# Two batches of down sums kept in SBUF in the joining phase of a four-block kernel

### Which function is being tuned?

```python
x = x + _layernorm(_L0_attn_ref(_layernorm(x), ...))   # state space model
x = x + _layernorm(_L0_ffn_ref(_layernorm(x), ...))    # mixture of experts, top 2 of 8, and a shared expert
x = x + _layernorm(_L1_attn_ref(_layernorm(x), ...))   # gated delta rule, 16 heads
x = x + _layernorm(_L1_ffn_ref(_layernorm(x), ...))

# in _L0_ffn_ref
act = silu(gu[..., :F]) * gu[..., F:]
y = einsum('tef,te,ehf->th', act, combine, down_weights)
sgu = x @ shared_gate_up.T
sact = silu(sgu[:, :Fs]) * sgu[:, Fs:]
y = y + sact @ shared_down.T

# in _L1_attn_ref
q, k, v = conv(x @ Wq), conv(x @ Wk), conv(x @ Wv)     # causal, 4 taps, then silu
```

### What does the change do?

The two kept batches' sums go to two tiles that are free in this phase, `first.conv` and `first.xs0`, and VectorE reads them there. The stores to DRAM, their semaphores and the reloads of these batches are gone, and so are the waits for them in `load`. `first.xs0` gets its content for the next phase later, once all sums of the experts are done. In ScalarE's list the fifth copy stands behind the first `scale_y`, and the sixth behind the first `scale_x`.

```diff
+        kept_sum = {b: tile for b, tile in zip(KEPT, (first.conv, first.xs0))}
+        shared_sum = lambda b, c: kept_sum[b][:, c, :] if b in KEPT else shared[b][:, c, :]
@@ sync
             def load(b):
-                e.dma_start(shared[b % 2][:, :, :], rows(io["y_shared"], b)).then_inc(shared_loaded[b % 2], 16)
+                if b not in KEPT:
+                    e.dma_start(shared[b][:, :, :], rows(io["y_shared"], b)).then_inc(shared_loaded[b], 16)
...
                 if b + 2 < NB:
-                    e.wait_ge(y_done, TPB * (b + 1))
                     e.wait_ge(x_stored, 16 * (b + 1))
-                    for stored in down_stored:
-                        e.wait_ge(stored, 16 * (b + 1))
                     load(b + 2)
...
                 if b == 1:
...
-                    e.wait_ge(xt_stored, 16 * 2)
-                    e.dma_start(first.xs0[:, :, :], io["xt_d"][0]).then_inc(delta_loaded, 16)
                 if b == 2:
...
+                    e.wait_ge(xt_stored, 16 * 2)
                     e.dma_start(tab["xs1"][:, :, :], io["xt_d"][1]).then_inc(delta_loaded, 16)
+                    e.wait_ge(y_done, TPB * NB)
+                    e.dma_start(first.xs0[:, :, :], io["xt_d"][0]).then_inc(delta_loaded, 16)
...
-            for stored in down_stored:
-                e.wait_ge(stored, 16 * len(downs) // STAGES)
@@ scalar
             def take_down(i):
                 b, c = downs[i]
                 e.wait_ge(down_ready, i + 1)
-                if i >= STAGES:
-                    e.wait_ge(down_stored[i % STAGES], 16 * (i // STAGES))
-                e.activation(first.conv[:, i % STAGES, :], pj[i % PJ][:, :], ACT.Copy).then_inc(down_copied, 1)
-                e.wait_ge(down_copied, i + 1)
-                e.dma_start(rows(io["y_shared"], b)[:, c, :], first.conv[:, i % STAGES, :]).then_inc(down_stored[i % STAGES], 16)
+                e.activation(kept_sum[b][:, c, :], pj[i % PJ][:, :], ACT.Copy).then_inc(down_copied, 1)
...
-            for i in range(5):
+            for i in range(4):
                 take_down(i)
             scale_y(0)
+            take_down(4)
+            scale_x(0)
             take_down(5)
-            scale_x(0)
             take_down(6)
             take_turned(0)
             take_down(7)
@@ vector, sums(b)
-                e.wait_ge(shared_loaded[i], 16 * (b // 2 + 1))
+                if b in KEPT:
+                    e.wait_ge(down_copied, TPB * KEPT.index(b) + TPB)
+                else:
+                    e.wait_ge(shared_loaded[b], 16)
...
-                    e.scalar_tensor_tensor(y[:, c, :], picked[i][0][:, c, :], weight(0, c), shared[i][:, c, :], ALU.mult, ALU.add).then_inc(half_sum, 1)
+                    e.scalar_tensor_tensor(y[:, c, :], picked[i][0][:, c, :], weight(0, c), shared_sum(b, c), ALU.mult, ALU.add).then_inc(half_sum, 1)
```

More of the change, by code:

```diff
@@ L1413, in phase_moe_out @@
     PJ = 3
-    STAGES = 4
     with ExitStack() as st:
@@ L1456, in phase_moe_out @@
         delta_loaded = sem("delta_loaded")
-        down_ready, down_copied, down_stored = sem("down_ready"), sem("down_copied"), [sem(f"down_stored{i}") for i in range(STAGES)]
+        down_ready, down_copied = sem("down_ready"), sem("down_copied")
         downs = [(b, c) for b in KEPT for c in range(TPB)]
+        kept_sum = {b: tile for b, tile in zip(KEPT, (first.conv, first.xs0))}
+        shared_sum = lambda b, c: kept_sum[b][:, c, :] if b in KEPT else shared[b][:, c, :]
         block = st.enter_context(nc.Block())
```

### Where does the old version spend its time?

The page is one execution under the profiler, slowest core; times in us unless marked ns, Lnnn a source line. Parts: engine busy times, 40 slices in busy tenths (PEclk is TensorE's granted clock), DMA queues, the critical chain, the costliest instruction groups (busy, mean ns, idle before and its releaser), DMA issues. The chain is left out here.

```text
span 2799.2 us, 37756 instructions
## 1 busy us (share of the span) xinstructions
PE 2715.9 (97%) x13269; PEld 1518.0 (54%) x13270; DVE 1753.7 (63%) x4341; ACT 1216.7 (43%) x2256; POOL 603.2 (22%) x662
## 2 busy tenths in 40 slices
PE   8999999999999889999999999999999999999998
PEld 3444444445565345666566665666566665664432
DVE  5767763011111376777877778777887778635986
ACT  4646441111211245455655555455654556332243
POOL 1111101401111311133213331233312332120000
PEclk9999999999999989999999999999999999999999
DMA  3101125022114751002110011001110011127313
GB/s 136 51 1 46 34 90 210 27 89 109 61 66 153 292 224 50 16 32 73 65 46 30 33 69 69 32 31 46 69 69 31 32 43 65 61 90 264 117 49 105
DMA packets 78763, 222.12 MB, mean 79 GB/s; under 512 B 12128, under 2 KB 13056, under 8 KB 69504
## 3 DMA queue, kind: packets, MB, share of 16 engines
q1 hardware_dynamic: 59280, 173.71, 17.1%
q0 software_dynamic: 8944, 27.30, 3.0%
q10 hardware_dynamic: 10368, 18.88, 1.8%
HBM read 164.11 MB, written 55.75 MB: 79 GB/s over the span
## 5 line engine op out<-in xcount | busy, mean ns | idle before, releaser
L2558 DVE SCALAR_TENSOR_TENSOR c_conv<-c_ps_pj,c_conv_t,c_conv 128x511 f32<-128x511 f32 (+2 forms) x450 | 336.0, 747 | 33.5 <-ACT c_conv L2377 22.9
L2051 POOL TENSOR_SCALAR c_gate<-c_gate 128x512 f32<-128x512 f32 x64 | 38.0, 622 | 981.8 <-DVE c_block_L L2591 981.8
L2127 PE MATMUL c_ps_pj<-c_xs,c_w_v 128*128 128x512 f32 x480 | 225.8, 593 | 0.0
L2127 PE MATMUL c_ps_pj<-c_xs,c_w_q 128*128 128x512 f32 x360 | 173.0, 610 | 0.0
L2148 PE MATMUL c_ps_pj<-c_w_g,c_xs 128*128 128x512 f32 x384 | 172.7, 592 | 0.0
L2127 PE MATMUL c_ps_pj<-c_xs,c_w_k 128*128 128x512 f32 x360 | 164.4, 593 | 0.0
L2377 ACT ACTIVATE c_conv<-c_ps_pj,c_conv_t 128x512 f32<-128x512 f32 x150 | 116.4, 776 | 48.6 <-issue 27.2
L2440 ACT ACTIVATE c_err<-c_negL 32x128 f32<-32x128 f32 x256 | 78.5, 307 | 135.8 <-DVE c_negL L2624 131.1
L1373 DVE TENSOR_TENSOR x_act<-x_hs,x_ps_u 128x352 f32<-128x352 f32 x36 | 18.8, 521 | 173.8 <-ACT x_hs L1358 173.8
L2588 DVE TENSOR_TENSOR c_block_X<-c_block_X,c_block_t 128x58 f32<-128x58 f32 (+6 forms) x448 | 117.7, 263 | 15.4
L2585 DVE TENSOR_TENSOR c_block_t<-c_block_L,c_block_X 128x58 f32<-128x58 f32 (+6 forms) x448 | 117.5, 262 | 14.9
(11 more groups left out here) (614 smaller groups left out, 6001.1 us busy)
## 6 DMA issues: line engine op xcount, KB each, us to landing
c_xs<-xt_d SPq DMA_DIRECT2D x16, 1024.0 KB, 4.8
c_G<-cum_d SPq DMA_DIRECT2D x16, 1024.0 KB, 4.6
ot_d<-c_oT ACTq DMA_DIRECT2D x64, 256.0 KB, 2.0
b_w_gu<-in_w_gu SPq DMA_DIRECT2D x8, 1408.0 KB, 22.0
y_slots<-x_y SPq DMA_DIRECT2D x36, 256.0 KB, 2.0
d_x<-x SPq DMA_DIRECT2D x32, 256.0 KB
d_switch<-in_switch_w SPq DMA_DIRECT2D x4, 2048.0 KB, 17.3
a_x<-in_x SPq DMA_DIRECT2D x7, 1024.0 KB, 7.4
```

Source lines behind the costliest of these rows:

```text
L2127: mm = e.matmul(bank_of[xb][u][:, :], w["kqv"[u // HG]][:, k, (u % HG) * DH:(u % HG + 1) * DH], xs[xb][:, k, :], start=(k == 0), stop=(k = ...
L2558: e.scalar_tensor_tensor(oc, bank_of[buf][u][:, 0:SEQ - s], conv_t[buf][:, m, h, TAPS - 1 - s:TAPS - s], oc, ALU.mult, ALU.add).then_inc(c ...
```

### How fast was the old version?

| | before |
|---|---|
| median of 3 runs | 2799.01 us (2795.96 to 2800.29) |
| the profiled execution: its time, and its span in the trace | 2800.96 us, 2799.2 us |
| TensorE matmul (PE) busy | 2715.9 us, 97% |
| VectorE (DVE) busy | 1753.7 us, 63% |
| ScalarE (ACT) busy | 1216.7 us, 43% |
| GpSimd (POOL) busy | 603.2 us, 22% |
| mean granted TensorE clock | 0.986 |
| the joining phase | 924 to 1072 us of the span |
| TensorE busy in it | 126.96 of 148 us |

### What happened to the run time?

The edit hardly moved the run time (-0.34%).

The changed kernel takes 2788.72 us (median of 11 runs, 2784.30 to 2793.28) against 2799.01 us (11 runs, 2792.11 to 2802.58): a ratio of 0.9966, 95% interval 0.9956 to 0.9976, or 10.3 us.

What follows compares the result with a forecast made beforehand. No engine is full; the joining phase is a ScalarE, VectorE, TensorE relay with a late first hand-over. The turn 6.2 us earlier plus 3.7 us gave some 10: 2799 - 10 = 2789; predicted 2790 us, between 2785 and 2798.

Steps and rivals of the forecast that it cites:

- the sum of 10 us: Joining phase: turn 6.2 us earlier plus 3.7 us before the first projection, so the end moves some 10 us.
- the only other thing the fifth copy waits for is the store of the first one ... That wait goes: ScalarE's fifth copy in the joining phase: 8.64 us idle put down to the first copy's store, four slots; change removes it.
- The norm: 9.5 us earlier forecast: ScalarE's norm of batch 0: starts near 950.0 instead of 959.55, behind the fourth copy ending at 949.9.
- The doubt: Cause of the 8.64 us before ScalarE's fifth copy: perhaps not the store but, say, instructions late on busy DMA engines.
- its branch: If something other than the store held ScalarE, the wait may stay and the gain shrink to 1 to 6 us.
- The turn: TensorE's turn of the first tile: from 968.4 to 962.2, 6.2 us earlier, limited by its first seven down sums.
- From the turn to the first projection: TensorE stretch of 13.0 us expected to take about 9.3, another 3.7, with ScalarE free and TensorE not idle before.
- All after it is handed on: After the first projection, work passes on in order, so the end moves as much, some 10 us.
- The late reload: Reload of the first activations, for the next phase: lands well before its reader; in the slower case delays it 4 us.

### Why was the prediction right, and which step of it failed?

**The size and the sign were right.** Forecast were 2790 us (2785 to 2798) and a chance of 0.72 for faster by over 0.2%; measured were 2788.72 against 2799.01 us, a ratio of 0.9966 (0.9956 to 0.9976), or 10.3 us. That the sum of 10 us met the median that closely is in part luck: it was worked out from one execution with a late release, and the median came near it because most runs were like that one. On one chip 25 of 33 runs of the kernel before took over 2797 us; on another, where 11 of 23 did, its median was 2796.28 us, and the gain there would probably have been smaller.

**The main cause.** The norm of batch 0 no longer stands behind ScalarE's fifth copy of a down sum, and that copy was held by a release of TensorE, the semaphore by which it says that a sum is done, that arrived late. In the profiled execution of before, the sum's matmuls ended at 951.91 us and the copy started at 958.55, though the norm's means had been ready at 948.43. With ScalarE's list reordered and nothing else changed (the fifth copy behind the first norm, the sixth behind the second), the kernel took 2793.46 against 2799.82 us, a gain of 6.4 us beside the 10.3 of the whole change. Holding back three weight loads and the gathers of batch 2, so that the DMA engines were empty at the end of the fifth and sixth sums, with the old order and all stores, had the release on time in the profiled execution and gave 3.4 us (2792.87 against 2796.28 us, on the chip where 11 of 23 runs of before took over 2797 us; none of its own 12 did).

**The step that failed: "the only other thing the fifth copy waits for is the store of the first one ... That wait goes".** The prediction put the 8.64 us idle ahead of the fifth copy down to the wait for a free slot. The trace shows that wait, as an instruction of its own in ScalarE's queue, over at 950.31, 0.03 us behind the item ahead of it, and the update of TensorE's semaphore at 958.53, 0.02 us ahead of the copy. With eight slots, so that no copy waits for a store, and nothing else changed, the kernel took 2795.83 us, a ratio of 0.9992 (0.9979 to 1.0005), and even in the fastest of its runs the fifth copy was 1.5 us late. That interval alone would allow a gain of 6 us; the trace of before decides. The releaser that the profile names, TensorE, was the right one; the prediction overruled it since the matmuls' recorded end was too early to explain the wait. The sum held all the same, because the norm's new place takes it out from behind that copy whatever holds it.

**The norm: 9.5 us earlier forecast, 11.9 measured.** The forecast kept the fourth copy where it had been, ending at 949.9. That copy was itself 2.6 us late (949.32 for a sum that ends at 946.76), and after the change it came on time. The difference did not reach the turn, which TensorE's sums set.

**The doubt was well placed, its branch was not.** The prediction feared that a hold of another origin would stay and leave 1 to 6 us. The hold was of another origin and does stay: with the stores put back in the changed kernel, the fifth copy was 5.4 us late. But it costs nothing there, as the norm is ahead of it and only the second norm, which has slack behind TensorE's seventh sum, waits. The example that it named, instructions of ScalarE arriving late, was not it: had the copy come late as an instruction, the semaphore's update would stand near 951.91 and not at 958.53. Busy DMA engines do have a part, by way of that semaphore.

**The turn: right.** Forecast 6.2 us earlier, from 968.4 to 962.2, at the end of the seventh sum; measured 6.4 us, counted from the start of the phase, with no gap behind that sum. TensorE's seven sums are the floor: with the old order and the DMA engines empty at the end of the fifth and sixth sums, the turn came at the same 37.8 us into the phase.

**From the turn to the first projection: 9.3 us forecast, 10.3 measured** (13.0 before). The eighth sum ran in 5.3 us in place of 6.8, as forecast: TensorE had no 6.20 us idle ahead, and the granted clock was 1.00 (962 to 969 us) where it had been 0.79 (973.8 to 981 us). The eighth copy was then 1.8 us late for its own sum, a second late release that the forecast had no term for.

**"All after it is handed on": mis-sized.** Of the 9.1 us at the first projection, 7.2 were left at the end of the phase. Behind its 2.60 us idle, TensorE ran the first three projections in 12.23 us against 10.54, with a granted clock of 0.57 (a mix of 1.2 and 2.4 GHz) between 972 and 976 us where before it was 1.00 for the same matmuls (the stretch and its length in us, busy time and count of PE, PEld, DVE, ACT and POOL, granted clock, DMA share, GB/s):

```profile
972.00:976.00 4.00, 4.00 (x6) 1.54 (x5) 3.12 (x5) 2.87 (x4) 0.00 (x0) 0.57 0.95 354
```

What brings the spans to 10.4 us apart lies outside the phase, 1.1 us ahead of it and 2.1 behind, in code that did not change. With the stores put back in the changed kernel the phase took 137.6 us, 10.7 below before, so the 7.2 is one execution and not the change's measure.

**The late reload** of the first activations cost nothing that shows: TensorE's pause into the next phase was 3.75 us after and 4.11 us before.

**What stays open.** Keeping the sums in SBUF, in the old order, gave 3.0 us with an interval that includes no gain (a ratio of 0.9977 to 1.0004), so how the remaining 4 us divide between the missing stores, the missing reloads and chance is not settled. Nor is it shown that the release was late in each run over 2797 us, as one execution of each kernel was profiled and not all of these were typical: those with eight slots, with the sums in SBUF in the old order and with the stores put back were the fastest or second fastest of their kernel. Weights and gathers were held back together, so whether full DMA engines as such or the gathers' packets make the release late is open too.

### What carries over to other kernels?

Where an engine runs its list in order, ask of each item what its release can cost in a bad execution, not in the mean, and put what feeds the longest chain ahead of an item that has slack, even if the item's release is due first on paper. When a wait ends long after its releaser's recorded end, look for its other waits as separate instructions before blaming one of them, and compare when such a wait ended with the end of the item ahead of it: here 950.31 against 950.28. The recorded length of the wait says nothing, as 17 ns are also recorded for one that ended 2.8 us behind the item before it. Compare the spread of single runs as well as medians: over 2797 us were 25 of 33 runs of the kernel before, 2 of 11 with the new order alone and none of 11 of the changed kernel. And look where the profiled execution lies in that spread before you read a median from its trace.

### What did the runs show of the hardware?

- TensorE's semaphore reached ScalarE up to 8.6 us behind the recorded end of the last matmul, while TensorE itself kept its pace of 5.15 us a sum. For the fifth sum it was 6.6 us in the kernel before, 8.6 with two weight loads issued later, 5.4 with the stores put back in the changed kernel, and 1.5 to 1.6 in two more.
- Every such delay of the fifth copy fell where the DMA engines' share was 1.02 to 1.05. At a share of 0.13 the fifth and sixth copies started 0.04 us behind their sums. Full engines were no guarantee of a delay either: one execution had the fifth release on time among them, and in the one with the share of 0.13 the third and fourth had been on time at 1.01 to 1.03. By what path a full DMA side delays a semaphore of TensorE no run here shows.
- The delay varies from one execution to the next: 1.5 to 8.6 us in five profiled executions, 0.04 in two. The times go with it, though they do not show it run by run: 25 of 33 runs of the kernel before on one chip and 11 of 23 on another took over 2797 us; of the changed kernel none of 11 did.
- A wait's own instruction does not show how long it waited: a wait of ScalarE that ended 2.8 us behind the item ahead of it is recorded with 17 ns, as is one that ended 0.03 us behind.
